# One more 128-row product per block in the edge ranking loops of a fused GNN and MoE kernel

### What does this kernel compute?

```python
edge_index = jnp.stack([src, dst])
x = x + _L0_gnn_ref(_layernorm(x), edge_weight, src, dst)      # segment_sum over edges
x = x + _L0_ffn_ref(_layernorm(x)[None], ...)[0]               # MoE
x = x + _L1_gnn_ref(_layernorm(x), edge_index, ...)            # two GAT layers
x = x + _L1_ffn_ref(_layernorm(x)[None], ...)[0]               # MoE
x = x + _L2_gnn_ref(_layernorm(x), edge_index, edge_weight, ...)  # GCN
x = x + _L2_ffn_ref(_layernorm(x)[None], ..., L2_ffn_edge_index)[0]
x = x + _L3_gnn_ref(_layernorm(x), edge_index, ...)            # two SAGE layers
x = x + _L3_ffn_ref(_layernorm(x)[None], ...)[0]               # MoE
return x
```

### What was edited?

One line is added to the second loop of `rank_products`: behind the block's third product a product of `ranker` with the block's mask, of the same number of columns, written to `psT`, which nobody reads at that point. It has no semaphore.

```diff
@@ -363,6 +363,7 @@
                     ahead(b)
                 nc.tensor.matmul(v["psR"][b % R][:, 0:C], v["row"][:, b, :], v["off16"][:, 0, :], start=False, stop=False)
                 nc.tensor.matmul(v["psR"][b % R][:, 0:C], v["row"][:, b, :], v["off16"][:, 1, :], start=False, stop=True).then_inc(v["ranked"], 1)
+                nc.tensor.matmul(v["psT"][:, 0:C], v["ranker"][:, :], v["mask"][:, b, :], start=True, stop=True)
```

### What does the profiler show before the change?

The page is one execution under the profiler, slowest core; times in us unless marked ns, Lnnn a source line. Parts: engine busy times, 40 slices in busy tenths (PEclk is TensorE's granted clock), DMA queues, the critical chain, the costliest instruction groups (busy, mean ns, idle before and its releaser), DMA issues. The chain is left out here.

```text
span 7575.2 us, 105726 instructions
## 1 busy us (share of the span) xinstructions
PE 5032.7 (66%) x21008; PEld 3784.4 (50%) x21009; DVE 3445.0 (45%) x11807; ACT 2457.7 (32%) x8279; POOL 3600.5 (48%) x3760
## 2 busy tenths in 40 slices
PE   3376776775777678766767756665964456445797
PEld 0144443564666566654444656665733233324676
DVE  3276667215444344454666623334244444445211
ACT  2154442114777577722444411111320001000222
POOL 4416660564555455534555165553436553663221
PEclk6697776896767766778888855555986667666899
DMA  3003331213333233223222100011223332332455
GB/s 63 3 14 83 83 82 51 71 46 106 82 84 76 76 83 82 73 90 109 80 80 80 39 7 6 6 7 21 73 89 84 84 81 63 87 86 72 152 179 171
DMA packets 298407, 549.64 MB, mean 73 GB/s; under 512 B 86168, under 2 KB 180034, under 8 KB 297922
## 3 DMA queue, kind: packets, MB, share of 16 engines
q0 software_dynamic: 165344, 389.02, 19.8%
q1 hardware_dynamic: 119852, 146.38, 6.0%
q10 hardware_dynamic: 13110, 13.08, 0.5%
HBM read 478.43 MB, written 69.80 MB: 72 GB/s over the span
## 5 line engine op out<-in xcount | busy, mean ns | idle before, releaser
L1438 PE MATMUL psM<-G,S 128*128 x3328 | 1254.9, 497 | 1028.5 <-DVE XN L1489 569.1
L1402 POOL DMA_INDIRECT G<-table_ones,ids x1176 | 1134.8, 965 | 1125.0 <-ACT ids L1371 775.8
L1438 PEld LDWEIGHTS psM<-G,S 128*128 128x128 f32 x3328 | 726.8, 244 | 1388.5 <-issue 1300.2
L1242 PE MATMUL psM<-G,S 128*128 128x260 f32 (+1 forms) x2752 | 911.2, 490 | 306.9 <-ACT G L1165 145.5
L1192 POOL DMA_INDIRECT G<-table_gat,ids x840 | 809.3, 963 | 550.7 <-issue 278.4
L1489 DVE TENSOR_TENSOR XN<-XN,psM 128x257 f32 (+1 forms) x1680 | 704.2, 419 | 726.8 <-issue 464.1
L1242 PEld LDWEIGHTS psM<-G,S 128*128 128x128 f32 x2752 | 706.9, 306 | 458.5 <-issue 232.1
L1165 ACT ACTIVATE G<-G 128x64 f32<-128x64 f32 x3360 | 825.6, 333 | 12.6 <-issue 5.7
L1260 DVE TENSOR_TENSOR acc<-acc,psM 128x260 f32 (+1 forms) x1388 | 452.4, 326 | 773.3 <-PE psM L1242 201.8
L1218 PE MATMUL psE<-AD,St 128*128 x2800 | 524.8, 316 | 349.9 <-ACT St L1158 263.0
L1218 PEld LDWEIGHTS psE<-AD,St 128*128 128x128 f32 x2800 | 543.5, 280 | 400.3 <-issue 377.0
(11 more groups left out here) (464 smaller groups left out, 7626.0 us busy)
## 6 DMA issues: line engine op xcount, KB each, us to landing
w1s<-in_L_ffn_W SPq DMA_DIRECT2D x32, 1024.0 KB, 8.8
w2s<-in_L_ffn_W SPq DMA_DIRECT2D x32, 1024.0 KB
land<-out_by_choice SPq DMA_DIRECT2D x75, 256.0 KB, 3.6
G<-table_ones,ids POOLq DMA_INDIRECT x1176
G<-table_gat,ids POOLq DMA_INDIRECT x840
rows_by_token<-XN SPq DMA_DIRECT2D x20, 640.0 KB, 3.3
G<-table_ffn_gat,ids POOLq DMA_INDIRECT x548
table_ones<-XN SPq DMA_DIRECT2D x10, 640.0 KB
```

What stands on the lines that cost most here:

```text
L1242: nc.tensor.matmul(psM[:, j, 0:W], S[:, g % GB, j, :], G[:, g, j, :], start=True, stop=True).then_inc(summed, 1)
L1402: pool.indirect_dma_start(G[:, k % RG * EG + j, :], None, table, bass.IndirectOffsetOnAxis(ids[:, k % GB, j:j + 1], 0)).then_inc(gathered[ ...
L1438: nc.tensor.matmul(psM[:, j, 0:W], S[:, g, j, :], G[:, bass.ds(at[g * EG + j], 1), :].rearrange("p a w -> p (a w)"), start=True, stop=True ...
```

### How fast was the old version?

| what | value |
|---|---|
| time, median of 3 runs | 7580.46 us (7570.37 to 7582.47) |
| the profiled execution's own time | 7576.88 us |
| its span | 7575.2 us |
| mean granted TensorE clock | 0.732 |
| busy: PE, PEld, DVE, ACT, POOL | 66%, 50%, 45%, 32%, 48% |
| PE instructions | 21008 |

### What did the forecast say?

It took TensorE to set LF's pace, with LA's loop alike and both on the path: 7580.5 us plus 18.8 us (8.1 in LA, 10.7 in LF) makes about 7599 us. It predicted 7597 us, between 7558 and 7610 us.

### Did it help?

New time over old: 1.0042, so close to no change.

The changed kernel takes 7606.49 us (median of 10 executions, 7585.09 to 7620.82) where the kernel before takes 7574.47 us (10 executions, 7555.63 to 7582.47). The ratio is 1.0042 with a 95% interval of 1.0028 to 1.0056, that is 32 us slower, between 21 and 42 us. The profiled execution took 7610.48 us, with a span of 7608.8 us and a mean granted clock of 0.733.

The account below looks back on a forecast made before the run.

Parts of the forecast that it names:

- The price of the columns: LA's and LF's loops: added product costs only its columns at 1.2 GHz, 0.33 and 0.43 us per block, 8.1 and 10.7 us.
- The clock: LA's and LF's loops: 128-row products as half of all, a little less than likely enough for 2.4 GHz; then about 7566 us.
- a kernel faster by over 0.2%: Whole kernel: outcome given chance 0.20, its strongest way being 2.4 GHz in both LA's and LF's loops.
- The step that failed is LB: LB's loop: VectorE waits 7.84 us of each 8.40 us block for something not TensorE, so a fourth product hides there.
- a higher clock: Point set at 7597 us, a little under the sum of about 7599 us, for part of a loop at the higher clock.

### Why was the prediction right, and where it was wrong?

The kernel ranks three edge lists in 25 blocks each: LA and LB with 391 columns, LF with 512. It got slower, 7606.49 us against 7574.47 us, mainly because TensorE sets the pace of the loops of LA and LF, and each block there now has a fourth product to stream at 1.2 GHz. LA's loop grew by 8.5 us, LF's by 10.4 us. With the product in these two loops alone the kernel took 7741.36 us where the kernel before took 7718.75 us on the same, slower chip: 19 us slower by the ratio of 1.0025 (1.0005 to 1.0046), 22.6 us by the medians. With the product cut to 8 columns the loops were within 1.3 and 0.8 us of their old length, so it is the columns that cost, not the instruction or its weights.

- *The price of the columns was forecast right.* The prediction took 391 and 512 columns at 1.2 GHz, 0.33 and 0.43 us per block, because the next block's first product needs the same weights: 8.1 us in LA and 10.7 us in LF. Measured: 1.20 to 1.53 us and 1.50 to 1.92 us per block, 8.5 and 10.4 us per loop. The Trainium skill ("TensorE: Matmul & The Clock Gate", section "Wait — 56ns, not 53.3ns?") gives N divided by 1.2 GHz from one product's start to the next while the array is cold; this trace agrees, with 0.42 us more per block for 512 columns.
- *The clock was forecast right, with too little certainty.* The prediction held it a little less than likely that half of the products on 128 rows would bring 2.4 GHz, and set its point at 7597 us, under its own sum of 7599 us, for that. The granted clock was 0.50 in both loops, also with a second added product (three of five on 128 rows), with TensorE's record busy all the time in LF. The prediction had given a chance of 0.20 to a kernel faster by over 0.2%. Products on all 128 rows with only 25 columns of weights, back to back, had brought it to 1.00 just ahead of LF's loop. The Trainium skill (the same page, "Part 1: The HAM clock gate") ties the clock to how busy the engine has been; this trace doesn't bear that out by the record alone, which is busy for 46.00 of 46 us at 0.50.
- *The step that failed is LB.* The prediction said that VectorE waits there for something that isn't TensorE, so that a fourth product hides. VectorE, which takes each finished block out of its bank, waits for TensorE's signals: in the kernel before, LB's last product had ended by 292.5 us and VectorE took its bank at 316.5 us. Signals the other way are not late: where VectorE frees a bank (its record ends at 190.35 us) TensorE starts at 190.41 us. TensorE's signals come late while GpSimd scatters LA's records, at a pace set by the number of TensorE's instructions: 8.40 us per block with three products, 11.20 us with four, 14.0 us with five, that is 2.8 us per product, and still 11.20 us when the fourth has only 8 columns. LB costs 4.9 us with the whole change and 5.2 us when the product is added in LB alone. It is no more because the late signals catch up when the scatter's work is over: five blocks then went through in 2.5 us, and the last ones at 1.53 us. So LB's end follows the scatter's: its last fold stands 21.8 us behind the start of the last scatter with three products, 26.7 us with four, 33.2 us with five.
- *What is left.* LA, LB and LF make 23.8 us of the measured 32 us (21 to 42 us). The single pair of traces has 33.6 us, and what it has beside the loops wanders by over 10 us up and down in stages that the change doesn't touch. With two added products the loops give 49.0 us and the time 42 us (28 to 57 us), so a further cost that grows with the number of added products isn't seen; a small one isn't excluded either. Where the other 8 us of the 32 come from is open.

That the range of 7558 to 7610 us held the 7606 us is in part luck. The prediction added to 7580.5 us, the median of three executions of the kernel before, 6 us above its median of ten. The step that it forecast was 16.5 us (18.8 us by its sum) against the measured 32 us: 5 us of the difference is LB, 2 us what it took off for a higher clock, and the other 8 us are those that stay open.

What holds the signals back is not settled. They come at multiples of 0.7 us, 12, 16 and 20 to a block, and they go on being late for some 20 us behind GpSimd's last scatter, which points to the scatter's transfers rather than to GpSimd's own instructions; no run took the scatter away. A rival that no run tests is the recording: a block has 6, 8 or 10 recorded instructions of TensorE (weight loads and products), and 1.4 us for each gives the 8.40, 11.20 and 14.0 us, so it may be the writing of their records that delays the signals. The times can't settle it: with the product in LB alone the kernel took 7729.21 us, a ratio of 1.0017 (0.9994 to 1.0041).

### What carries over to other kernels?

A product added to raise TensorE's clock was paid for in full here, at the low clock, where TensorE sets the pace; look first at whether a nearly always busy loop already stays at the low clock, and try the addition alone before counting on the gain. When an engine waits and the profile names no releaser ("remote"), look in the kernel at whose signal the wait names. If that engine's record ended long before, as here, ask what paces its signals before calling the wait a place to hide more of its instructions.

### What did the runs show of the hardware that was not expected?

In the profiled executions, while GpSimd issues its scatter (one indirect transfer every 1.26 us), the signals of TensorE's finished products reach VectorE at 2.8 us per product, weight load and matmul together, whether the added product has 8 or 391 columns (11.20 us for a block of four either way); TensorE and VectorE themselves work in short bursts between. Whether it is so without recording isn't shown.

TensorE's clock stayed at 0.50 over 35 us (before), 46 us (one added product) and 55 us (two) of back-to-back products in LF's loop, in which two products of each block have 25 rows.
